# Channel mix: gate and value products with the tokens on the partitions of the result

## The chip, the cores and the metric

The program runs on one core of a Trainium2 chip. The metric is the device time of the whole launch in microseconds. The kernel before has a median of 728.1 us over three runs (726.97 to 728.19).

## The reference, cut to what matters

x has 4096 tokens of width 256. After a layer norm (xn) two parts are added: an RWKV layer, and a mixture of 8 experts of which each token uses 2.

```
h = layer_norm(x1, ln2);  hh = time_shift(h)          # x1: after the time mix
kk = (h * cm_mk + hh * (1 - cm_mk)) @ Wkey.T           # 256 -> 1024
kv = silu(kk) @ Wval.T                                 # "value", 1024 -> 256
sr = sigmoid((h * cm_mr + hh * (1 - cm_mr)) @ Wcr.T)   # "gate", 256 -> 256
x  = x1 + sr * kv
out = x0 + x + sum over 8 experts of w_e * (silu(xn @ w1.T) * (xn @ w3.T)) @ w2.T
```

## The kernel before

The program has two stages. The **mix stage** (about 0 to 406 us) computes the RWKV layer in 8 blocks of 512 tokens and prepares the experts. The **expert stage** runs 71 tiles of 128 (token, expert) pairs and adds their results into the output by indirect DMAs of GpSimd.

Each engine has its own list of steps, written out by hand; semaphores tie them. After a start written out step by step, a loop over passes p = 2 to 9 serves several blocks at once: block a = p gets its output product and second norm, block c = p-1 its channel mix (gate, keys, values), block f = p-2 the end of it (`gated`, `finished`), block n = p+1 its first products, and expert e = p-1 is split into two fp16 halves and stored to DRAM. A pass begins on TensorE (PE) with `out_product`.

Two kinds of product stand side by side. Most (`product`, line 1458) have features on the partitions of the result: weights are stationary, 512 tokens move, and weight and activation are each split into a high and a low F32R part, so that one product is three matmuls. The parts of an activation come from ScalarE (`high`, line 655) and VectorE (`low`, line 1088). `out_product` (line 1506) has tokens on the partitions: 128 tokens of `av` are stationary, 256 columns of `wout` move, in plain fp32. The trace shows each fp32 matmul as two instructions, so its 8 matmuls are 16 rows.

The channel mix of a block, in the order in which it is passed on:
- VectorE mixes the input of the gate (`mix_cr`) and of the keys (`mix_ck`) into the one buffer `mixf_vc`; each is split into `chi` and `clo`.
- PE: `gate_product`, 4 weight tiles x 3 = 12 F32R matmuls of 512 columns into banks 6 and 7. ScalarE takes its tanh (`gates`, line 705). Banks 6 and 7 are then used by `keys`, whose first step waits for that tanh.
- PE: `keys` 0 to 7; ScalarE takes the silu of each (`key`, line 714); PE: `values` 0 to 7 (line 1547), each 2 fp32 matmuls of 512 columns into banks 0 and 1.
- VectorE `gated` (line 1185): uu = (tanh + 1) * value. It has features on partitions.
- PE `gated_turn` (line 1526), in the next pass behind `gate_product`: 8 transposes bring uu to tokens on partitions. VectorE `finished` (line 1191) adds it to the sum `xx`; SyncE (SP) stores that.

In pass 8 SP (`mix_io`) waits for `m_x2` of block 6, which `finished` signals, and stores that block. Only then does it issue the loads of the first six experts' weights (line 370, 12 DMAs of 768 KB). Behind them in the same list stand the stores of the last expert and the first transposing DMAs of the expert stage (line 415), without which PE can't begin that stage.

## Time and profile before

| what | us |
|---|---|
| median of three runs | 728.1 |
| the profiled execution, its own time | 730.14 |
| its span | 728.3 |
| PE busy | 668.3 (92%) |
| weight loads (PEld) busy | 423.8 (58%) |
| VectorE busy | 432.2 (59%) |
| ScalarE busy | 391.5 (54%) |

The page's busy shares are a mean over both stages. The chain of waits tells which engine sets the end; the windows by stage tell where PE is full; the timelines of PE, VectorE and ScalarE tell what the rare gaps of PE wait for. "Idle before" is the gap ahead of an instruction and its releaser. A matmul's listed duration contains its latency, so the rate of a stream is read from the chain, where the pieces do not overlap.

### The profile page before, as it was taken

How to read it: one execution, taken by the hardware profiler on the slowest of the kernel's cores; microseconds unless marked ns; L12 is line 12 of the kernel's file. 1: busy time of each engine (PE TensorE's matmuls, PEld its weight loads, DVE VectorE, ACT ScalarE, POOL GpSimd, SP SyncE). 2: the span in 40 equal slices, each digit the busy share in tenths (PEclk: the TensorE clock that was granted, in tenths of full speed). 3: DMA queues.
4: the chain of work that ended last, by engine and by line, in shares of the span. 5: the costliest groups of instructions: out<-in, count | busy, mean ns of one | idle time of the engine just before them, and what ended most of it. 6: DMA issues, size and time to landing. Idle time of an engine off the chain costs nothing.

```text
span 728.3 us, 11555 instructions
## 1 busy us (share of the span) xinstructions
PE 668.3 (92%) x3274; PEld 423.8 (58%) x3275; DVE 432.2 (59%) x761; ACT 391.5 (54%) x617; POOL 308.8 (42%) x293
## 2 busy tenths in 40 slices
PE   2899999999999999999999688999999999999980
PEld 2465676667777676775666244555655655565550
DVE  6799698786978778677485143444444444444420
ACT  3556765876747577574645044454545445454530
POOL 6342000000017878670500015566666676666532
PEclk9999999999999999999999899999999999999995
DMA  8633114123051520604349999899999999999952
GB/s 315 226 117 123 52 34 173 58 109 152 1 230 30 201 62 2 241 21 178 116 184 399 350 219 136 147 175 157 174 146 181 156 172 168 159 173 152 160 89 26
DMA packets 156442, 108.51 MB, mean 149 GB/s; under 512 B 119568, under 2 KB 148496, under 8 KB 155120
## 3 DMA queue, kind: packets, MB, share of 16 engines
q1 hardware_dynamic: 140432, 89.17, 45.6%
q0 software_dynamic: 15680, 18.69, 18.0%
q8 instruction: 19, 0.31, 0.2%
q14 instruction: 23, 0.19, 0.1%
q10 hardware_dynamic: 288, 0.15, 0.1%
HBM read 49.51 MB, written 30.55 MB: 110 GB/s over the span
## 4 chain that ended last, share of the span: by engine, by line
PE 81%; DMA 7%; ACT 4%; DVE 3%; issue 3%; POOL 1%; POOLq 0%; ACTq 0%; DVEq 0%
PE ps L1458 23%; PE ps L1688 23%; PE ps L1547 13%; PE ps L1699 12%; DMA out<-yb,slot_to 4%; PE ps L1506 4%; PE ps L1420 2%; PE ps L1436 2%; DMA xt<-xs 2%; PE ps L1557 1%; DMA htr<-hs 1%; PE ps L1526 1%; ACT ht L646 1%; DMA x<-x_in 0%; DVE flo L1088 0%
## 5 line engine op out<-in xcount | busy, mean ns | idle before, releaser
L1688 PE MATMUL ps<-ew,xt 128*128 x852 | 197.9, 384 | 4.5 <-DMA xt<-xs 4.5
L550 POOL DMA_INDIRECT out<-yb,slot_to x71 | 112.7, 1588 | 125.3 <-DMA out<-yb,slot_to 72.7
L1688 PEld LDWEIGHTS ps<-ew,xt 128*128 128x128 f16 x852 | 83.9, 99 | 92.9 <-issue 8.4
L1395 DVE SCALAR_TENSOR_TENSOR hh<-ps,gsc,sa 128x512 f32<-128x512 f32 x71 | 53.3, 751 | 139.2 <-ACT sa L873 130.1
L1699 PE MATMUL ps<-ew,htr 128*128 x852 | 105.8, 274 | 11.5 <-issue 6.6
L1547 PE MATMUL ps<-sk,wval 128*128 128x512 f32 x256 | 114.9, 593 | 0.0
L873 ACT ACTIVATE sa<-ps,unx 128x512 f32<-128x512 f32 x71 | 48.8, 687 | 122.7 <-PE ps L1688 122.7
L1699 PEld LDWEIGHTS ps<-ew,htr 128*128 128x128 f16 x852 | 79.9, 98 | 44.1 <-issue 29.1
L535 POOL DMA_INDIRECT xg<-xn_scratch,slot_from x71 | 74.2, 1045 | 61.6 <-DVE xs L1250 50.4
L505 POOL DMA_INDIRECT slot_scratch<-pay,slot x64 | 78.3, 1224 | 23.7 <-issue 19.5
L1547 PEld LDWEIGHTS ps<-sk,wval 128*128 128x128 f32 x256 | 47.8, 190 | 49.0 <-issue 46.1
L489 POOL TENSOR_SCALAR rstd<-mv 128x4 f32<-128x4 f32 x8 | 2.0, 251 | 168.7 <-DVE mv L1171 168.7
L1458 PE MATMUL ps<-chi,whi 128*128 128x512 f32 x160 | 69.8, 436 | 1.5 <-ACT tc L705 1.0
L1401 DVE TENSOR_TENSOR hs<-hh,hs 128x512 f16<-128x512 f32 x71 | 49.3, 695 | 29.3 <-ACT hs L880 29.1
L880 ACT ACTIVATE hs<-hh 128x512 f16<-128x512 f32 x71 | 44.7, 629 | 39.1 <-DVE hh L1395 35.8
L1458 PE MATMUL ps<-chi,wlo 128*128 128x512 f32 x160 | 63.2, 395 | 0.0
L1458 PE MATMUL ps<-clo,whi 128*128 128x512 f32 x160 | 63.2, 395 | 0.0
L714 ACT ACTIVATE sk<-ps 128x512 f32<-128x512 f32 x64 | 37.3, 599 | 30.0 <-PE ps L1458 30.0
L1458 PE MATMUL ps<-fhi,whi 128*128 128x512 f32 x96 | 40.5, 421 | 3.7 <-DVE flo L1088 3.6
L1458 PE MATMUL ps<-flo,whi 128*128 128x512 f32 x96 | 38.3, 399 | 0.0
L1458 PE MATMUL ps<-fhi,wlo 128*128 128x512 f32 x96 | 38.2, 398 | 0.0
L1458 PEld LDWEIGHTS ps<-chi,whi 128*128 128x128 f32 x160 | 30.2, 188 | 11.8 <-issue 3.9
(184 smaller groups left out, 961.6 us busy)
## 6 DMA issues: line engine op xcount, KB each, us to landing
stage<-wexp_in SPq DMA_DIRECT2D x8, 1536.0 KB, 9.8
ew<-ew_scratch SPq DMA_DIRECT2D x16, 768.0 KB, 10.7
ew_scratch<-ehi SPq DMA_DIRECT2D x8, 768.0 KB, 6.2
ew_scratch<-elo SPq DMA_DIRECT2D x8, 768.0 KB, 7.5
x<-x_in SPq DMA_DIRECT2D x8, 512.0 KB, 6.4
xx<-x_in SPq DMA_DIRECT2D x8, 512.0 KB, 4.0
out<-xx SPq DMA_DIRECT2D x8, 512.0 KB, 3.0
xn_scratch<-xq SPq DMA_DIRECT2D x6, 512.0 KB, 3.1
```

The lines of the kernel that those rows point to most:

```text
L505: pool.indirect_dma_start(out=slot_d, out_offset=rows_of(slot, i), in_=pay[:, 2 * i:2 * i + 2], in_offset=None).then_inc(*r_sc.one)
L535: pool.indirect_dma_start(out=xg[i % GR][:], out_offset=None, in_=xn_d, in_offset=rows_of(slot_from, i)).then_inc(*e_g[i % GR].one)
L550: pool.indirect_dma_start(out=out, out_offset=rows_of(slot_to, i), in_=yb[i % YR][:], in_offset=None, compute_op=ALU.add).then_inc(*e_add[ ...
L714: act.activation(sk[n % SK][:], ps[:, 6 + q % 2, :], ACT.Silu).then_inc(*m_sk.one)
L873: act.activation(sa[i % 2][:], ps[:, UP[i % 2][0], :], ACT.Silu, scale=unx[:, i:i + 1]).then_inc(*e_sa.one)
L880: act.activation(hs[i % 2][:, 0:F], hh[i % 2][:], ACT.Copy).then_inc(*e_hhi.one)
L1395: dve.scalar_tensor_tensor(hh[i % 2][:], ps[:, UP[i % 2][1], :], gsc[:, i:i + 1], sa[i % 2][:], ALU.mult, ALU.mult).then_inc(*e_h.one)
L1401: dve.tensor_tensor(hs[i % 2][:, F:2 * F], hh[i % 2][:], hs[i % 2][:, 0:F], ALU.subtract).then_inc(*e_hlo.one)
L1458: last = pe.matmul(ps[:, bank, :], ww[:, a:a + P], t[:, c, :], start=(c == 0 and i == 0), stop=(c == HC - 1 and i == 2))
L1547: last = pe.matmul(ps[:, m, :], wval[:, a:a + P], sk[(KQ * c + q) % SK][:], start=(q == 0), stop=(q == KQ - 1))
L1688: last = pe.matmul(ps[:, bank, :], xt[v % XR][:, t, :], ew[:, bass.ds(off + (part + w + c * F), F)], start=(c == 0 and n == 0), stop=(c == ...
L1699: last = pe.matmul(ps[:, DOWN[v % 4], 0:H], htr[v % HR][:, t, :], ew[:, bass.ds(off + (part + W2 + k * H), H)], start=(k == 0 and n == 0), ...
```

## The change

- `gate_product` gets the form of `out_product`: the mixed input, kept in plain fp32 in a buffer of its own (`cr`), is stationary 128 tokens at a time, 256 columns of `wcr` move; 8 fp32 matmuls. The steps `high_cr` and `low(CMR)` are gone. `wcr` is loaded by a DMA of its own; the second chunk of weights that is split into parts is 2048 columns instead of 2560.
- `values`: 128 tokens of the silu are stationary, 256 columns of `wval` move; 4 fp32 matmuls of 256 columns in place of 2 of 512.
- So tanh and value have tokens on partitions. `gated_turn` and its semaphore are gone; `finished` reads uu from SBUF.
- `mix_cr` now waits for the gate product of the block before (it reads `cr`); `mix_ck` no longer waits for `low(CMR)`. The gate waits for the mix itself. `out_product` and `gate_product` of block 0 wait for all three weight loads.

```diff
-        chi, clo = ([tensor(f"{n}{u}", [P, HC, BT], F32R) for u in range(2)] for n in ("chi", "clo"))
+        chi = tensor("chi", [P, HC, BT], F32R)
+        cr = tensor("cr", [P, HC, BT], F32)
+        clo = tensor("clo", [P, HC, BT], F32R)
+        wcr = tensor_at("wcr", [P, HC * H], F32, whi_at + 4 * WCR)
...
+            sp.dma_start(wcr[:], wmix[:, WCR:WKEY]).then_inc(*wv_ld.one)
...
             def mix_cr(a):
+                need(dve, m_cr, a)
+                mixed(CMR, a, h2t, cr)
+
+            def mix_ck(a):
                 if there(a + 1):
                     dve.wait_ge(*m_low[MV].at(a + 2))
                 else:
                     dve.wait_ge(*m_low[CMK].at(a))
-                mixed(CMR, a, h2t)
-
-            def mix_ck(a):
-                dve.wait_ge(*m_low[CMR].at(a + 1))
                 mixed(CMK, a, h2t)
...
             def finished(f):
 
-                dve.wait_ge(*m_utp.at(f + 1))
+                dve.wait_ge(*m_u.at(f + 1))
                 dve.wait_ge(*m_acc.at(f + 1))
-                dve.scalar_tensor_tensor(xx[f % 2][:], rows(0), 0.5, xx[f % 2][:], ALU.mult, ALU.add).then_inc(*m_x2.one)
+                turned = uu[:, :, :].rearrange("p b (j n) -> p (b j) n", n=H)
+                dve.scalar_tensor_tensor(xx[f % 2][:], turned, 0.5, xx[f % 2][:], ALU.mult, ALU.add).then_inc(*m_x2.one)
...
                 if there(a):
-                    low(CMR, a, clo[1], chi[1])
                     mix_ck(a)
                     summed(a)
...
-                pe.wait_ge(*m_low[CMR].at(c + 1))
+                pe.wait_ge(*m_mix[CMR].at(c + 1))
                 need(pe, m_sk, KQ * c)
-                product(6, WCR, H, 0, chi[1], clo[1])
-                product(7, WCR, H, 1, chi[1], clo[1]).then_inc(*m_cr.one)
-
-            def gated_turn(f):
-
-                pe.wait_ge(*m_u.at(f + 1))
                 for j in range(BJ):
-                    for c in range(HC):
-                        a = (j % 2) * H + c * P
-                        last = pe.transpose(ps[:, j // 2, a:a + P], uu[:, c, j * P:(j + 1) * P], id32[:])
-                last.then_inc(*m_utp.one)
+                    o = ps[:, 6 + j // 2, (j % 2) * H:(j % 2 + 1) * H]
+                    for k in range(HC):
+                        last = pe.matmul(o, cr[:, k, j * P:(j + 1) * P], wcr[:, k * H:(k + 1) * H],
+                                         start=(k == 0), stop=(k == HC - 1))
+                last.then_inc(*m_cr.one)
...
                 pe.wait_ge(*m_sk.at(KQ * c + q + 1))
-                for m in range(HC):
-                    a = q * H + m * P
-                    last = pe.matmul(ps[:, m, :], wval[:, a:a + P], sk[(KQ * c + q) % SK][:],
-                                     start=(q == 0), stop=(q == KQ - 1))
+                for j in range(BJ):
+                    last = pe.matmul(ps[:, j // 2, (j % 2) * H:(j % 2 + 1) * H], sk[(KQ * c + q) % SK][:, j * P:(j + 1) * P],
+                                     wval[:, q * H:(q + 1) * H], start=(q == 0 and j % 2 == 0),
+                                     stop=(q == KQ - 1 and j % 2 == 1))
                 last.then_inc(*m_val.one)
...
                 if there(c):
                     gate_product(c)
-                if there(f):
-                    gated_turn(f)
                 if there(n):
                     first_turn(n)
```

The order of PE at the start of pass 2, before: the last rows of the gate's 12 matmuls (chi_120 and clo_122 are the parts of its input), `gated_turn` (L1526), `first_turn` (L1420) and the first key rows.

```order
L1458 MATMUL ps<-chi_120,wlo 128x512
L1458 MATMUL ps<-chi_120,whi 128x512
L1458 MATMUL ps<-clo_122,whi 128x512
L1458 MATMUL ps<-chi_120,wlo 128x512
L1526 MATMUL ps<-id_49,uu 128x128 x8
L1420 MATMUL ps<-id_49,hn 128x128 x8
L1458 MATMUL ps<-chi_119,whi 128x512
```

The same place after the change, from the last step of `values` on: `out_product` (L1500), the gate (L1515), `first_turn` (L1414), the first key rows.

```order
L1536 MATMUL ps<-wval,sk_131 128x256 x4
L1500 MATMUL ps<-wout,av 128x256 x8
L1515 MATMUL ps<-wcr,cr 128x256 x8
L1414 MATMUL ps<-id_49,hn 128x128 x8
L1452 MATMUL ps<-chi,whi 128x512
L1452 MATMUL ps<-clo,whi 128x512
L1452 MATMUL ps<-chi,wlo 128x512
```

The gate is now one row of 8 matmuls of 256 columns, and nothing stands between it and `first_turn`.

VectorE at the end of pass 5, before. clo_122 is the low part of the gate's input, clo_121 that of the keys'; the three av rows are `weighted` and `received`, for the last of which PE's next `out_product` waits.

```order
L1218 SCALAR_TENSOR_TENSOR elo<-stage,scl,ehi 128x1024 x2
L1088 TENSOR_TENSOR clo_122<-mixf_vc,chi_120 128x1024
L1082 SCALAR_TENSOR_TENSOR mixf_vc<-dif,vec,h2t_146 128x512 x2
L1178 TENSOR_TENSOR xx_118<-xx_118,xn_141 128x1024
L1138 SCALAR_TENSOR_TENSOR av<-ps,e_138 128x1024
L1140 TENSOR_TENSOR av<-av,rb 128x1024
L1088 TENSOR_TENSOR clo_121<-mixf_vc,chi_119 128x1024
L1146 SCALAR_TENSOR_TENSOR av<-e_138,av 128x1024
```

The same place after the change.

```order
L1215 SCALAR_TENSOR_TENSOR elo<-stage,scl,ehi 128x1024 x2
L1079 SCALAR_TENSOR_TENSOR mixf_vc<-dif,vec,h2t_145 128x512 x2
L1175 TENSOR_TENSOR xx_118<-xx_118,xn_140 128x1024
L1135 SCALAR_TENSOR_TENSOR av<-ps,e_137 128x1024
L1137 TENSOR_TENSOR av<-av,rb 128x1024
L1085 TENSOR_TENSOR clo<-mixf_vc,chi 128x1024
L1143 SCALAR_TENSOR_TENSOR av<-e_137,av 128x1024
```

One row of 1024 elements is gone ahead of `received`, and the mix for the keys no longer stands behind it.

ScalarE near the end of pass 6, before: the load of the routing table, the high part of the gate's input, two silus, and the two exponentials that `weighted` needs.

```order
L603 DMA tabs<-slot_scratch 128x142
L655 ACTIVATE chi_120<-mixf_vc 128x1024
L714 ACTIVATE sk_131<-ps 128x512
L714 ACTIVATE sk_132<-ps 128x512
L692 ACT_TABLE_LOAD
L692 ACTIVATE rb<-e_138 128x1024
L693 ACTIVATE e_138<-e_138 128x1024
```

The same place after the change.

```order
L608 DMA tabs<-slot_scratch 128x142
L715 ACTIVATE sk_130<-ps 128x512
L715 ACTIVATE sk_131<-ps 128x512
L693 ACT_TABLE_LOAD
L693 ACTIVATE rb<-e_137 128x1024
L694 ACTIVATE e_137<-e_137 128x1024
```

The high part of the gate's input is gone ahead of the exponentials.

## Rows read from the trace of the kernel before

**Rows 1.** The page's chain that ended last, shares by engine and line.

```profile
PE ps L1458 23%; PE ps L1688 23%; PE ps L1547 13%; PE ps L1699 12%; DMA out<-yb,slot_to 4%; PE ps L1506 4%; PE ps L1420 2%; PE ps L1436 2%; DMA xt<-xs 2%; PE ps L1557 1%; DMA htr<-hs 1%; PE ps L1526 1%; ACT ht L646 1%; DMA x<-x_in 0%; DVE flo L1088 0%
```

**Rows 2.** Windows by stage: length, busy us (count) by engine, PE clock, DMA share, GB/s.

```profile
207.40:250.70 43.30, 43.30 (x181) 30.72 (x181) 34.61 (x56) 29.46 (x39) 26.45 (x24) 1.00 0.32 118
...
397.00:412.90 15.90, 10.07 (x30) 4.66 (x28) 5.72 (x8) 2.65 (x7) 2.50 (x2) 0.97 1.05 390
```

**Rows 3.** Groups of PE instructions by form: busy us, mean ns | idle before.

```profile
L1547 PE MATMUL ps<-sk,wval 128*128 128x512 f32 x256 | 114.9, 593 | 0.0
...
L1506 PE MATMUL ps<-wout,av 128*128 128x256 f32 x128 | 29.3, 382 | 1.8 <-DVE av L1146 1.8
```

**Rows 4.** Weight loads of the output product, columns as in rows 3.

```profile
L1506 PEld LDWEIGHTS ps<-wout,av 128*128 128x128 f32 x128 | 24.0, 190 | 8.2 <-DVE av L1146 3.4 <-issue 1.9
```

**Rows 5.** Chain of waits, the pass from 207.39: start us, us, what.

```profile
207.39 3.45 PE ps L1506 x16
210.84 2.79 PE ps L1458 x12
213.64 0.87 PE ps L1526 x8
214.51 0.87 PE ps L1420 x8
...
243.85 6.87 PE ps L1547 x16
```

**Rows 6.** Chain of waits, 375 to 428 us.

```profile
375.56 2.79 PE ps L1458 x12
...
378.38 1.04 ACT tc L705
...
379.55 5.81 PE ps L1458 x24
...
399.80 12.95 DMA xt<-xs
...
421.22 6.74 DMA htr<-hs
```

**Rows 7.** PE timeline, instructions that waited: start us, us, what, [idle before].

```profile
141.73 1.09 PE L1420 MATMUL ps<-id,hn 128*128 128x128 f32 x8 [1.12 <-ACT hn L634]
...
295.79 3.72 PE L1506 MATMUL ps<-wout,av 128*128 128x256 f32 x16 [0.85 <-DVE av L1146]
...
340.27 3.72 PE L1506 MATMUL ps<-wout,av 128*128 128x256 f32 x16 [0.90 <-DVE av L1146]
```

**Rows 8.** DVE timeline: start us, us, what; start of pass 4, end of pass 5.

```profile
207.49 1.22 DVE L1185 SCALAR_TENSOR_TENSOR uu<-tc,ps 128x1024 f32<-128x1024 f32 x1 [1.64 <-issue]
...
287.27 1.22 DVE L1088 TENSOR_TENSOR clo<-mixf_vc,chi 128x1024 fp32r<-128x1024 f32 x1
...
293.38 1.22 DVE L1088 TENSOR_TENSOR clo<-mixf_vc,chi 128x1024 fp32r<-128x1024 f32 x1
294.52 1.22 DVE L1146 SCALAR_TENSOR_TENSOR av<-e,av 128x1024 f32<-128x1024 f32 x1
```

**Rows 9.** ACT timeline, near the end of pass 6.

```profile
330.08 1.06 ACT L655 ACTIVATE chi<-mixf_vc 128x1024 fp32r<-128x1024 f32 x1 [2.74 <-DMA slot_scratch<-pay,slot]
```

**Rows 10.** DVE timeline, 375 to 381 us.

```profile
375.15 1.23 DVE L1088 TENSOR_TENSOR clo<-mixf_vc,chi 128x1024 fp32r<-128x1024 f32 x1
376.30 1.21 DVE L1185 SCALAR_TENSOR_TENSOR uu<-tc,ps 128x1024 f32<-128x1024 f32 x1
...
379.65 1.23 DVE L1191 SCALAR_TENSOR_TENSOR xx<-ps,xx 128x1024 f32<-128x1024 f32 x1
```

**Rows 11.** DMA issue of SP that starts loading expert weights.

```profile
381.49 6.93 SPq L370 DMA_DIRECT2D ew<-ew_scratch  x12
```

**Rows 12.** Short windows, columns as in rows 2.

```profile
378.00:380.00 2.00, 1.67 (x12) 1.32 (x11) 1.79 (x7) 1.03 (x1) 0.00 (x0) 1.00 0.94 399
380.00:382.00 2.00, 2.00 (x11) 1.61 (x10) 0.88 (x1) 0.60 (x1) 0.00 (x0) 1.00 0.30 122
```

## What the change will do to the time

> **What bounds the kernel now.** I read the page's chain of waits first: its largest lines are PE's matmuls of the mix stage (L1458, L1547, L1506) and of the expert stage (L1688, L1699) [rows 1]. The change touches the mix stage alone. The windows by stage say how full PE is there: in the pass from 207.4 to 250.7 us it is busy for 43.30 of 43.30 us, at a granted clock of 1.00, while VectorE and ScalarE are busy for 34.6 and 29.5 [rows 2]. So each us of PE added or saved in a pass moves the pass, and work taken from the other two counts only where PE waits for them. PE's timeline shows such places: 1.12 us at 141.73 for ScalarE, and two waits of `out_product` for VectorE's `received`, 0.85 us at 295.79 and 0.90 at 340.27 [rows 7]. Then I looked at how the mix stage hands over. Between 397.0 and 412.9 PE is busy for 10.07 of 15.9 us, but the DMA share is 1.05 at 390 GB/s [rows 2]: the first transposes of the expert stage, issued at 399.80, land only after 12.95 us [rows 6]. In front of them stand the expert weights, 9.4 MB, whose issue begins at 381.49 [rows 11]. In 380 to 382 the DMA share is only 0.30 [rows 12], so this block of transfers starts when it is released and runs full from there. Its release is `finished` of block 6, which starts at 379.65 and takes 1.23 us [rows 10]. PE's end of the mix stage has some 7 us of slack against it. The term to find is therefore the shift of that one instruction, not the shift of PE's end.
>
> **The gate product, PE.** Before: 12 F32R matmuls, 2.79 us. The new form is that of `out_product` just ahead of it: 8 fp32 matmuls as 16 instructions, 3.45 us [rows 5]. That is +0.66 us for each block, 7 times up to the release (blocks 0 to 6), +4.6 us. The eighth lies behind the release and in the slack.
>
> **The value products, PE.** Before, 16 instructions of 512 columns take 6.87 us [rows 5], 0.429 each. `out_product` has 0.2156 for one of 256 columns. A block has 32 and will have 64: 13.74 against 13.80 us, +0.06 a block, +0.4 for seven. The weight loads double, from 32 to 64 a block; each takes 190 ns [rows 4] and fits under a matmul of 215, as the 3.45 us for 16 pairs shows.
>
> By the Trainium skill, page "TensorE: Matmul & The Clock Gate", section "The mechanism", weight loads overlap with running matmuls only when their row groups differ; these loads fill all the rows of the array. By that, 16 pairs of 190 and 215 ns would take 6.5 us and not the 3.45 of rows 5, so the trace disagrees; what it would make of the change is the third rival.
>
> **The turn, PE.** `gated_turn` goes: 0.87 us [rows 5], six times up to the release (passes 2 to 7). What is late next is the tanh of the gate. In pass 8, where no other work stood behind the turn, PE ended the gate at 378.35 (375.56 + 2.79), the tanh ran 378.38 to 379.42, and the keys started at 379.55 [rows 6]: 1.20 us from the gate's end to the keys is the floor. In passes 2 to 6 two turns of 0.87 covered it (1.74); now one does, and 0.33 us of waiting comes in. So the turn gives back 0.54 in each of these five passes, 2.7 us. In pass 7 there is no `first_turn`; the turn was hidden in the 1.20 us and its removal gives nothing. Sum for PE up to the release: 4.6 + 0.4 - 2.7 = +2.3 us.
>
> **Work taken from VectorE and ScalarE.** One low part of 1.22 us and one high part of 1.06 a block [rows 8, 9]. In pass 5, VectorE runs without a gap from 287.27 to the end of `received` at 295.74, and PE waits for that. Without the row at 287.27 all behind it, spaced 1.14, comes earlier by 1.14; the wait was 0.85 and is gone, if only by 0.3 us. In pass 6 ScalarE is held for 2.74 us by the routing scatter and then starts at 330.08 with the gate's high part [rows 9]; the exponentials that `weighted` needs move up by about 1 us, against a wait of 0.90. `received` follows VectorE's own rows, which lose 1.22 as well, so this one goes too, by some 0.2 us. After a wait `out_product` also takes 3.72 instead of 3.45 [rows 5, 7], its first weight load being bare. Gain: 0.85 + 0.90 + 2 x 0.27 = 2.3 us. The wait at 141.73 stays: it ends a chain of ScalarE that starts at the first key of its pass and holds none of the removed instructions.
>
> **The release.** PE's shift at the end of the values of block 6 is then +2.3 - 2.3 = 0. VectorE's `gated` started at 376.30, held up by the low part for the keys that ran from 375.15 [rows 10]; in pass 4 it starts 0.10 us after PE is done (207.49 against 207.39) [rows 5, 8]. In pass 8 that would be 375.66. The low part comes earlier by the removed 1.22 us, so I take the full 0.64. The small scale steps and `finished` follow on VectorE without a gap, and the turn that they had to wait for is gone. **The release comes 0.6 us earlier.**
>
> **The rest costs nothing.** `wcr` is 256 KB, but the staged chunk is 256 KB smaller, and PE reaches `out_product` of block 0 long after wval is in; the cover is that time, and without it the cost would be that of one small issue, 0.6 us by the 6.93 that SP takes for twelve larger ones [rows 11]. `finished` reads SBUF: rows of its shape take 1.22 from SBUF (`received`) and 1.23 from PSUM (`finished` now) [rows 8, 10]. The wait of `mix_cr` for the gate of the block before is met half a pass ahead. Nothing queues behind it.
>
> Sum: profiled span 728.3 and 1.8 us around it (730.14) give 729.5; the median of the runs is 2.0 below the profiled execution, so on their scale **727.5 us** (728.1 - 0.6).
>
> **Bounds of what the trace doesn't show.** The new wait of 0.33 could be 0 (if the tanh came early) or 0.87 (nothing gained by the turn): five times, -1.7 to +2.7 us. The two waits that vanish could stay: +2.3. The `gated` start could stay at its old offset: +0.6. I take the middle value of each because rows show it in the same place. Weight loads under values: 0 by the rows, 190 ns each if bare.
>
> **Rivals.**
> 1. *The waits move and do not go (slower).* If `received` is still late in passes 5 and 6, because its margins are only 0.2 to 0.3 us and the chain in front comes from ScalarE or from GpSimd's scatter, the whole PE cost stands: -0.6 + 2.3 + 0.6 = +2.3 us, 730.4. It decides when the margin is used up. For it: the margins are thin, and the wait of 2.74 us [rows 9] is no work of VectorE or ScalarE. Against: both lists get shorter exactly ahead of the late instruction.
> 2. *The relief reaches further (faster).* If the wait of 1.12 us at 141.73 goes too, and the tanh wait is half, it is -0.6 - 1.1 - 0.8 = -2.5 us, 725.6. Against: no removed instruction lies in that chain.
> 3. *Weight loads are bare (slower).* 512 loads of values and 128 of the gate at 190 ns are 121.6 us; less the 7 us of slack, 728.1 - 0.6 + 115 = 842. The trace speaks against it with 128 instructions of the same form, beside the 256 of values now [rows 3]. The skill's rule above is this case.
> 4. *Other transfers set the start.* If the stores and the staged load issued at about 372 us are what holds the expert weights, PE's and VectorE's gains end in a wait for DMA and nothing moves: 728.1. For it: from 378 to 380 the DMA engines are still at 0.94. Against: they then fall to 0.30 before the release [rows 12].
>
> **How the numbers follow.** A difference of 0.2% (1.5 us) is about what a measurement of this kernel can tell from none. Forecast 0.50, with a range of its own of 726.2 to 729.2; rival 1 0.18; rival 2 0.15; rival 3 0.03; rival 4 0.14. Faster by over 0.2% (below 726.6) is rival 2 and a tenth of the forecast with its bound of -1.7: 0.22. Slower (above 729.6) is rival 1, rival 3 and little else: 0.21. Within: 0.57. The range leaves out rival 3 and the far ends of rivals 1 and 2: 725.6 to 730.6.
>
> **What will show it.** The gate's piece in the chain at 3.4 to 3.5 us with 16 instructions and values at 0.43 us per four instructions of two loads each (right), or over 0.5 (rival 3). Keys starting 1.2 us after the gate's end, about 0.3 us of it idle behind `first_turn`. No wait of `out_product` for VectorE in passes 6 and 7, or still one (rival 1). The first expert weight load at about 380.9 us and the first expert matmul at about 412.3. The forecast falls if that load moves by more than 1.5 us, or if it moves and the first expert matmul does not.

## The result, and the profile after

The changed kernel takes 730.02 us (median of 8 runs, 729.53 to 731.02) beside 727.39 us for the kernel before on the same chip: ratio 1.0039, 95% interval 1.0025 to 1.0052. It is slower by 2.6 us; the forecast was 727.5, 0.6 us faster. Two more sets of runs of the changed kernel gave 1.0028 each.

The page of the changed kernel: busy time by engine, then the chain's shares by line.

```profile
PE 667.9 (92%) x3498; PEld 471.8 (65%) x3499; DVE 421.5 (58%) x753; ACT 383.9 (53%) x609; POOL 311.0 (43%) x293
...
PE ps L1676 23%; PE ps L1452 16%; PE ps L1687 12%; PE ps L1536 10%; PE ps L1500 4%; DMA out<-yb,slot_to 3%; DMA ew<-ew_scratch 3%; PE ps L1515 3%; POOL slot_scratch L510 2%; PE ps L1430 2%; PE ps L1414 2%; PE ps L1547 1%; DMA htr<-hs 1%; ACT tc L706 1%; SPq L375 1%
```

PE is busy for as long as before, while VectorE and ScalarE are 10.7 and 7.6 us less busy, and weight loads rise by 48 us. New in the chain are `ACT tc`, the tanh, and `POOL slot_scratch`, the routing scatter (2%); both come back below. The chain of waits in pass 4 (start us, us, what) shows where it stands, to be held against [rows 5]:

```profile
207.52 3.45 PE ps L1500 x16
210.97 3.47 PE ps L1515 x16
214.46 1.03 ACT tc L706
215.50 0.14 issue
215.63 5.89 PE ps L1452 x24
...
244.45 6.91 PE ps L1536 x32
```

The gate takes 3.47 us (forecast 3.45), a block's values 6.91 for every 32 instructions (forecast 13.80 for 64). The keys, L1452 x24, take 5.89 us. In the kernel before, where nothing made them wait, the same pass had

```profile
215.38 5.65 PE ps L1458 x24
```

The 0.24 us more goes with the wait: behind it the first weight load (0.19 us, at 215.60) has no running matmul to hide under. In passes 3 and 5 it is 5.80 and 5.81 us against 5.58. PE's timeline (start us, us, what, [idle before]) has this wait in every pass, to be held against [rows 7]:

```profile
171.64 0.47 PE L1452 MATMUL ps<-chi,whi 128*128 128x512 f32 x1 [0.33 <-ACT tc L706]
...
215.63 0.47 PE L1452 MATMUL ps<-chi,whi 128*128 128x512 f32 x1 [0.34 <-ACT tc L706]
...
340.48 3.72 PE L1500 MATMUL ps<-wout,av 128*128 128x256 f32 x16 [0.62 <-DVE av L1143]
...
348.86 0.47 PE L1452 MATMUL ps<-chi,whi 128*128 128x512 f32 x1 [1.21 <-ACT tc L706]
```

It is 0.31 to 0.34 us in passes 2 to 6 and 1.21 in passes 7 and 8. The wait of `out_product` at 295.79 is gone; that at 340.27 has shrunk from 0.90 to 0.62 only (0.52 and 0.41 in the two other profiles of the changed kernel).

VectorE at the hand-over, to be held against [rows 10]:

```profile
374.75 1.23 DVE L1085 TENSOR_TENSOR clo<-mixf_vc,chi 128x1024 fp32r<-128x1024 f32 x1
376.61 1.22 DVE L1181 SCALAR_TENSOR_TENSOR uu<-tc,ps 128x1024 f32<-128x1024 f32 x1 [0.64 <-PE ps L1536]
...
379.97 1.23 DVE L1188 SCALAR_TENSOR_TENSOR xx<-uu,xx 128x1024 f32<-128x1024 f32 x1
```

`gated` now waits 0.64 us for PE, no longer for the low part. The release (end of the last row) is at 381.20.

**Pass by pass.** The `out_product` of block 0 started at 41.30 us in that profile and at 42.26 in that of the kernel before, so the passes are compared between the first repeat of the kernel before (e1) and the third set of the changed kernel (e15), where it starts at 42.32 and 41.90. The columns run from one start of `out_product` to the next; block 6's values end at 374.89 and 376.88.

| from the start of `out_product` | p1 | p2 | p3 | p4 | p5 | p6 | p7, to the end of the values |
|---|---|---|---|---|---|---|---|
| before, us | 43.72 | 44.71 | 43.53 | 43.33 | 45.24 | 44.54 | 35.28 |
| after, us | 44.66 | 45.17 | 44.02 | 43.86 | 44.60 | 44.45 | 36.03 |
| difference | +0.94 | +0.46 | +0.49 | +0.53 | -0.64 | -0.09 | +0.75 |
| as predicted | +0.72 | +0.18 | +0.18 | +0.18 | -0.67 | -0.99 | +0.45 |

The last row is the prediction's terms laid into the passes (a wait ahead of `out_product` counts to the pass it ends, the bare load behind it to the next). The sum is +2.4 us where the prediction has 0. Pass 1 is the least sure part of it: it took 43.7 to 44.5 us in five profiles with no edit ahead of it (the kernel before, e1, e2, e3, e9) and 44.5 to 44.7 in the changed kernel, while the passes behind it repeat within 0.1 us, the changed kernel's pass 6 within 0.2. Passes 2 to 7 alone are 1.5 us longer where the prediction has 0.7 us less, and this gap of 2.2 us is the one to explain.

### The profile page after: what moved, and what is told of

It is laid out like the page before. It is cut to its first block, busy times and chain, and to the rows that moved or that the text cites. A ratio compares the mean times of both kernels' runs of the same rounds, so it can differ in the third digit from the quotient of the medians.

```text
span 728.1 us, 11982 instructions
## 1 busy us (share of the span) xinstructions
PE 667.9 (92%) x3498; PEld 471.8 (65%) x3499; DVE 421.5 (58%) x753; ACT 383.9 (53%) x609; POOL 311.0 (43%) x293
## 4 chain that ended last, share of the span: by engine, by line
PE 73%; DMA 8%; ACT 5%; issue 5%; DVE 4%; POOL 3%; SPq 1%; POOLq 0%; ACTq 0%; DVEq 0%
PE ps L1676 23%; PE ps L1452 16%; PE ps L1687 12%; PE ps L1536 10%; PE ps L1500 4%; DMA out<-yb,slot_to 3%; DMA ew<-ew_scratch 3%; PE ps L1515 3%; POOL slot_scratch L510 2%; PE ps L1430 2%; PE ps L1414 2%; PE ps L1547 1%; DMA htr<-hs 1%; ACT tc L706 1%; SPq L375 1%
## 5 line engine op out<-in xcount | busy, mean ns | idle before, releaser
L1536 PE MATMUL ps<-wval,sk 128*128 128x256 f32 x512 | 115.4, 379 | 0.0
L1536 PEld LDWEIGHTS ps<-wval,sk 128*128 128x128 f32 x512 | 96.5, 190 | 13.6
L540 POOL DMA_INDIRECT xg<-xn_scratch,slot_from x71 | 75.0, 1056 | 62.2 <-DVE xs L1247 51.3
L510 POOL DMA_INDIRECT slot_scratch<-pay,slot x64 | 75.3, 1177 | 22.1 <-issue 19.5
L494 POOL TENSOR_SCALAR rstd<-mv 128x4 f32<-128x4 f32 x8 | 6.4, 798 | 170.4 <-DVE mv L1168 170.4
L877 ACT ACTIVATE hs<-hh 128x512 f16<-128x512 f32 x71 | 44.7, 629 | 38.1 <-DVE hh L1389 35.2
L1452 PE MATMUL ps<-chi,whi 128*128 128x512 f32 x128 | 53.6, 419 | 4.4 <-ACT tc L706 4.4
L1452 PE MATMUL ps<-chi,wlo 128*128 128x512 f32 x128 | 50.5, 394 | 0.0
L1452 PE MATMUL ps<-clo,whi 128*128 128x512 f32 x128 | 50.4, 394 | 0.0
L1452 PE MATMUL ps<-fhi,whi 128*128 128x512 f32 x96 | 39.8, 415 | 3.7 <-DVE flo L1085 3.6
L1452 PE MATMUL ps<-flo,whi 128*128 128x512 f32 x96 | 38.2, 398 | 0.0
L706 ACT ACTIVATE tc<-ps 128x1024 f32<-128x1024 f32 x8 | 8.2, 1024 | 56.8 <-PE ps L1515 56.8
L1452 PE MATMUL ps<-fhi,wlo 128*128 128x512 f32 x96 | 38.1, 397 | 0.0
## 6 DMA issues: line engine op xcount, KB each, us to landing
ew<-ew_scratch SPq DMA_DIRECT2D x16, 768.0 KB, 10.7
```

Of the source, the lines that this page charges most:

```text
L510: pool.indirect_dma_start(out=slot_d, out_offset=rows_of(slot, i), in_=pay[:, 2 * i:2 * i + 2], in_offset=None).then_inc(*r_sc.one)
L540: pool.indirect_dma_start(out=xg[i % GR][:], out_offset=None, in_=xn_d, in_offset=rows_of(slot_from, i)).then_inc(*e_g[i % GR].one)
L877: act.activation(hs[i % 2][:, 0:F], hh[i % 2][:], ACT.Copy).then_inc(*e_hhi.one)
L1452: last = pe.matmul(ps[:, bank, :], ww[:, a:a + P], t[:, c, :], start=(c == 0 and i == 0), stop=(c == HC - 1 and i == 2))
L1536: last = pe.matmul(ps[:, j // 2, (j % 2) * H:(j % 2 + 1) * H], sk[(KQ * c + q) % SK][:, j * P:(j + 1) * P], wval[:, q * H:(q + 1) * H], st ...
```

## The experiments

Times are medians, each beside the kernel before on the same chip. "Release" is the end of `finished` of block 6, "first product" the first matmul of the expert stage, "first add" the first indirect DMA into the output, all from the one profile of each run. A difference of under 1 us between two of these decides nothing: in four profiles with no edit ahead of the release (the kernel before, e1, e3, e9) it is at 380.05 to 380.88.

| run | kernel | us | ratio to before, 95% | release | first product | first add |
|---|---|---|---|---|---|---|
| e1 | before again | 727.08 | 1.0012 (0.9998 to 1.0026) | 380.23 | 412.25 | 430.43 |
| e2 | before, release late | 729.36 | 1.0039 (1.0022 to 1.0056) | 382.94 | 416.25 | 434.25 |
| e3 | before, low parts late | 727.33 | 1.0008 (0.9992 to 1.0024) | 380.57 | 412.70 | 431.93 |
| e9 | before, low parts later | 726.64 | 0.9996 (0.9982 to 1.0010) | 380.05 | 414.82 | 431.45 |
| e5 | after again | 729.01 | 1.0028 (1.0014 to 1.0043) | 381.72 | 415.13 | 433.14 |
| e15 | after, third | 729.04 | 1.0028 (1.0012 to 1.0044) | 381.56 | 414.89 | 433.30 |
| e4 | after, turn back | 728.80 | 1.0034 (1.0022 to 1.0045) | 382.19 | 415.63 | 432.88 |
| e12 | old gate form, rest new | 725.49 | 0.9992 (0.9976 to 1.0008) | 378.86 | 412.18 | 428.70 |
| e14 | after, old values form | 728.67 | 1.0020 (1.0005 to 1.0034) | 380.32 | 413.83 | 431.36 |
| e6 | after, finish early | 728.11 | 1.0017 (0.9998 to 1.0036) | 379.57 | 413.34 | 431.40 |
| e7 | after, gate first | 737.86 | 1.0148 (1.0122 to 1.0173) | 388.73 | 422.36 | 440.84 |
| e8 | gate first, finish early | 734.33 | 1.0097 (1.0072 to 1.0122) | 384.41 | 419.22 | 437.55 |
| e10 | after, tanh in halves | 723.98 | 0.9964 (0.9952 to 0.9976) | 376.96 | 410.21 | 428.29 |
| e16 | e10 + finish early | 724.92 | 0.9968 (0.9954 to 0.9982) | 376.26 | 410.35 | 429.10 |
| e11 | e16 + scatter 27, 27, 10 | 721.94 | 0.9939 (0.9924 to 0.9955) | 374.83 | 408.82 | 426.75 |
| e18 | e11 again | 722.98 | 0.9950 (0.9933 to 0.9967) | 375.00 | 408.73 | 427.52 |
| e13 | before, scatter 27, 27, 10 | 725.66 | 0.9986 (0.9970 to 1.0003) | 378.55 | 410.62 | 429.45 |
| e17 | e13 + tanh in halves | 725.13 | 0.9971 (0.9955 to 0.9987) | 377.62 | 409.83 | 428.64 |

### What the hand-over costs: e1, e2, e3, e9

e1 is the kernel before, unchanged.

> The kernel before, unchanged, profiled once more. Both theories: the passes of the mix stage repeat within 0.1 us each. If the profile on which the prediction rests was an execution with a late expert stage (its own time 730.1 against a median of 727.4), the new one has the first expert matmul within 1 us of 412.9 and a span 1 to 3 us shorter.

Passes 2 to 6 repeat within 0.1 us. Pass 1 does not (43.7 against 44.5 us), and the span is 5.1 us shorter at a first product only 0.7 us earlier.

e2, e3 and e9 put idle steps on VectorE: four ahead of `finished` of block 6, or four and ten ahead of the last expert's low parts.

```diff
# e2, in finished (e3 and e9: idle_steps(4), idle_steps(10) ahead of expert_low in pass 8)
+                if f == NB - 2:
+                    idle_steps(4)
```

> The kernel before with four idle steps of 512 elements on VectorE (some 0.6 us each, 2.5 us together) just ahead of the finishing step of block 6, so that the loads of the first six experts are released 2.5 us later and PE's own work stays. Theory of the prediction (the released transfers set the start of the expert stage): first expert matmul 2.5 us later, time +2.5 us. Rival (the first transposes of the expert stage, behind the store of the last expert, set it): within 0.5 us of the kernel before.

> The kernel before with the same four idle steps (2.5 us) on VectorE ahead of the low parts of the last expert in pass 8, so that its store and the first transposes are issued 2.5 us later and the release of the first six experts stays. Theory of the prediction: hidden, within 0.5 us of the kernel before. Rival: first expert matmul 2.5 us later, time +2.5 us.

> The kernel before, with ten idle steps on VectorE (each an addition on a 128x512 buffer) ahead of the last expert's low parts in pass 8. The release of the residual buffer, which stands ahead of them, is untouched; what moves is what VectorE issues later, and with it the input and issue of the transposing transfers. Theory A, only the release sets the start of the expert stage: release within 0.3 us of the repeated kernel before, first expert product within 0.5 us, time up by at most 0.5 us. Rival B, the issue of the transposes sets the start too, and the 1.3 us that kernels of the changed kind take more from the release to the first expert product come from their later issue: first expert product 1 to 3 us later at an unchanged release, time up by the same.

e2 moves the release by 2.7 us and the time by 2.4: the release does set the end. e3 alone is a weak test, since VectorE had nearly 2 us of idle time there. e9 is the better one. SP's timeline of e9, then PE's (same columns):

```profile
403.81 8.87 SPq L415 DMA_TRANSPOSE xt<-xs  x4
```

```profile
414.82 12.96 PE L1694 MATMUL ps<-ew,xt 128*128 x48 [7.20 <-DMA xt<-xs]
428.30 1.50 PE L1705 MATMUL ps<-ew,htr 128*128 x12 [0.52 <-issue]
```

Its transposes were issued 4.7 us later than in e1 (399.14) and the first expert product came 2.6 us later, yet the time is not changed. In e1 the same place had a second wait, which e9 has not:

```profile
426.56 1.50 PE L1699 MATMUL ps<-ew,htr 128*128 x12 [1.78 <-DMA htr<-hs]
```

So a later first product is partly given back by waits behind it. The first add is the better gauge (+1.0 us in e9), and the prediction's own gauge, the first expert matmul, was a poor one. The changed kernel issues its transposes at 401.44 to 401.95, some 2 us later than the kernel before; e9 issues them later still and loses nothing, so their issue is not where the change loses its time.

### The terms of the sum: e4, e5, e12, e14, e15

e5 and e15 are the changed kernel again.

> The changed kernel, unchanged, profiled once more on the chip on which the next three run. Its time 0.35 to 0.4% above the kernel before (+2.6 us); keys again 1.2 us after the gate's end with a first matmul of 0.47 us, and the first expert matmul 13 to 14 us after the first transpose of the expert stage is issued.

> The changed kernel a third time, beside the others of this call. Time 728.7 to 730.0, 0.28 to 0.39% above the kernel before. From the release to the first addition of the expert stage its two profiles so far show 52.4 and 51.4 us, those of the kernel before and its like 50.2 to 51.4. Theory A, the difference is chance: 51.4 or less here. Rival B, the changed kernel also loses some 1 us there: 51.8 to 52.5.

e4 puts the eight transposes back behind the gate product, their result unused.

```diff
+                if there(f):
+                    idle_turn(f)      # 8 transposes of uu, as gated_turn
```

> The changed kernel with eight idle transposes on PE put back where the turn of the gated output stood (their result is overwritten). If PE waits for the gate's tanh in its place, 0.33 us plus a bare first weight load of 0.25, a pass 2 to 6 gets longer by only 0.87 - 0.58 = 0.3 us, passes 7 and 8 by nothing: +1.5 us over the changed kernel. By the prediction's 0.33 alone: 0.54 a pass, +2.7 us. If the turn's removal had given its full time: 0.87 a pass, +6 us.

The chain of waits of e4, pass 4: the tanh is out of it, and the keys take their old time.

```profile
208.38 3.45 PE ps L1500 x16
211.84 3.45 PE ps L1515 x16
217.04 5.64 PE ps L1452 x24
```

By the rows the turn's removal bought 0.87 - 0.34 - 0.24 = 0.29 us a pass, and passes 2 to 5 of e4 are longer by 0.3 each (44.35 against 44.02 us in pass 3, 44.14 against 43.86 in pass 4). The expected +1.5 us does not show in the time, which is no worse than the changed kernel's (1.0034 against 1.0028 to 1.0039): the release is 0.5 to 1.0 us later, and the wait of `out_product` at 340 is hidden. Either way, removing 0.87 us of PE work a pass bought very little.

e12 keeps the new values and has no turn, but the gate is in the old form (12 F32R matmuls). The layout of its output is not the reference's.

> The kernel before with the new form of the value product and without the turn of the gated output, but with the gate product as before (fp32 halves at the fast rate, 512 columns). The layout of its output is not the reference's. It isolates the gate's form: gate product back to about 2.79 us a block from 3.45. Theory A: seven gate products cost the changed kernel 4.6 us on the path, so this one ends 3 to 5 us under the changed kernel and 1 to 2 us under the kernel before. Rival B, the passes are held by other waits (the low part ahead of the gated step, the scatter): the gate term is hidden for the most part, and this kernel is within 1.5 us of the changed one.

Its chain has `209.45`, 2.79 us for the gate. It is 0.36 to 0.47% (2.6 to 3.4 us) under the changed kernel, and not clear of the kernel before. Of the 4.6 us some are hidden, since the high and low parts are back and `out_product` waits again, 0.80 and 0.81 us at 293.95 and 338.22.

e14 has the old form of the values alone, in the changed kernel; its output's layout too is not the reference's.

> The changed kernel with the value products in their old form (two matmuls of 512 columns a step, not four of 256). The gated product then multiplies tiles of different layout, so the output's layout is not the reference's. It isolates the term that the prediction put at 0.06 us a block, 0.4 us in all. Theory A, that term is right: values 6.87 us a block instead of 6.91 to 6.93, time within 0.7 us of the changed kernel. Rival B, the doubled weight loads (64 instead of 32 a block) cost more than the chain shows, and part of what the changed kernel loses comes from here: time 1.5 to 2.5 us under the changed kernel.

Its chain has 6.87 us for 16 of them, and passes 2 to 5 are shorter by 0.06 to 0.17 us each, so the term is nearer 0.1 us a block than the 0.06 predicted. Its time is 0.4 us under e15. Its release is 1.2 us sooner, of which 0.6 is the shorter pass 6, where the wait of `out_product` is gone; little of this reaches the time. The doubled weight loads are no large part of the loss.

### The tanh wait: e10, e7, e8

e10 takes the tanh in two halves, a bank each, so that the first keys wait for bank 6 alone. (The cut below leaves out PE's second signal and the counts of those who wait for it.)

```diff
-                act.activation(tc[:], ps[:, 6:8, :], ACT.Tanh, scale=0.5).then_inc(*m_tc.one)
+                for h in range(2):
+                    act.wait_ge(*m_cr.at(2 * b + h + 1))
+                    act.activation(tc[:, h, :], ps[:, 6 + h, :], ACT.Tanh, scale=0.5).then_inc(*m_tc.one)
```

> The changed kernel, with the gate's tanh taken in two halves, a bank of PSUM each, so that the first half of the keys waits for one bank alone. Theory A, the wait ahead of the keys (0.33 us) and the bare first weight load behind it (0.24 us) are what the prediction missed: both go, about 0.57 us in each of passes 2 to 6, and up to 1.45 us in passes 7 and 8, so the release comes 3 to 4 us sooner than in the changed kernel and the time falls by 2 to 4 us, to the kernel before's or 1 us under it. Rival B, the time is held by the output waits and by what the transfers do at the release: the passes get shorter, the GpSimd scatter's wait in pass 7 grows by as much, and the time falls by under 1 us. What counts against both: the second tanh has a fixed cost of its own on ScalarE (some 0.2 us), and the second half of the keys waits for it.

Chain of waits of e10, pass 4, and ScalarE's timeline there:

```profile
206.44 3.45 PE ps L1501 x16
209.89 3.45 PE ps L1516 x16
213.34 0.87 PE ps L1415 x8
214.22 5.64 PE ps L1453 x24
```

```profile
211.71 0.60 ACT L707 ACTIVATE tc<-ps 128x512 f32<-128x512 f32 x1 [6.48 <-PE ps L1516]
213.38 0.61 ACT L707 ACTIVATE tc<-ps 128x512 f32<-128x512 f32 x1 [1.07 <-PE ps L1516]
```

The first half runs beneath the second half of the gate. No wait for `tc` is left in any pass, the keys take 5.64 us, and the release is 4.2 to 4.8 us sooner than in the changed kernel. The time turns from 0.28 to 0.39% over the kernel before to 0.36% under it. So it is the uncovered tanh that turns the change into a loss. The gain is larger than that loss, since the halves also remove waits that the kernel before has too: 0.34 us in pass 1, and in passes 7 and 8 the 1.20 us from the gate to the keys, part of it covered by the turn. What such waits are worth in the old forms, e17 and e13 below say by their ratios, with intervals that overlap: 1.1 us, beside 4.7 here.

e7 tried another cover: the gate product ahead of `out_product`. e8 adds the early finish (below).

```diff
-                if there(a):
-                    out_product(a)
                 if there(c):
                     gate_product(c)
+                if there(a):
+                    out_product(a)
```

> The changed kernel with PE's gate product ahead of the output product in passes 2 to 8, so that 3.45 us of other work lies under the gate's tanh. If the waits for the tanh are what the changed kernel pays: 0.33 + 0.25 us less in each of passes 2 to 6 and 1.2 + 0.25 in passes 7 and 8, and no wait of the output product for VectorE: -4.3 to -6 us against the changed kernel up to the transposes' issue, then held at the release: -4 us in time. If VectorE's residual, now 3.45 us later, becomes the bound: no gain or a loss up to 3 us a pass.

> Both edits. Release and transposes' issue both earlier, so neither holds the other back: -5 to -7 us against the changed kernel, that is -3 to -4 us against the kernel before. If one of the two orders costs elsewhere: not better than the gate-first kernel.

PE's timeline of e7, pass 4:

```profile
208.45 3.62 PE L1515 MATMUL ps<-wcr,cr 128*128 128x256 f32 x16
211.91 3.62 PE L1500 MATMUL ps<-wout,av 128*128 128x256 f32 x16
216.93 1.06 PE L1414 MATMUL ps<-id,hn 128*128 128x128 f32 x8 [1.41 <-DVE xn L1157]
```

A miss. The gate product was itself the cover for VectorE's `residual` behind `out_product`, on which the first turn waits. The tanh wait went, a longer one came. Passes 2 to 5 are longer than in e15 by 1.0 to 1.7 us each. Pass 6 is longer by 5.3: there ScalarE waits 10.94 us for the routing scatter (3.28 to 3.49 in the changed kernel), and PE 2.93 for ScalarE. e8 gives back 2.5 of those.

### The wait in pass 6, and GpSimd: e6, e16, e11, e13, e17, e18

ScalarE's timeline near the end of pass 6 of the changed kernel ([rows 9] before), and VectorE's:

```profile
331.24 1.09 ACT L715 ACTIVATE sk<-ps 128x512 f32<-128x512 f32 x2 [3.49 <-DMA slot_scratch<-pay,slot]
```

```profile
335.68 1.22 DVE L1135 SCALAR_TENSOR_TENSOR av<-ps,e 128x1024 f32<-128x1024 f32 x1 [3.99 <-ACT e L694]
```

VectorE idles 3.99 us for ScalarE, and ScalarE 3.49 for the routing scatter. The work taken from both is real and useless here: the scatter ends later. Its last DMA is issued at 327.58, before at 327.18, and takes longer to land; the chain of waits of the changed kernel has

```profile
327.58 3.21 DMA slot_scratch<-pay,slot
```

and the load that waits for it is issued at 330.81, before at 329.62. So the end of the scatter moved by 1.2 us, of which 0.4 is its issue and 0.8 the longer landing (2.4 us before). Against the start of the pass it is 0.9 to 1.1 us in all three profiles of the changed kernel. One part has a cause in the rows. GpSimd's timeline near 303 us, first the kernel before, then the changed one:

```profile
302.72 0.23 POOL L489 TENSOR_SCALAR rstd<-mv 128x4 f32<-128x4 f32 x1 [4.89 <-DVE mv L1171]
...
305.08 1.08 POOL L505 DMA_INDIRECT slot_scratch<-pay,slot  x1 [0.46 <-issue]
```

```profile
302.67 1.11 POOL L494 TENSOR_SCALAR rstd<-mv 128x4 f32<-128x4 f32 x1 [5.08 <-DVE mv L1168]
...
305.90 1.08 POOL L510 DMA_INDIRECT slot_scratch<-pay,slot  x1 [0.46 <-issue]
```

A step of four elements takes 1.11 us instead of 0.23. VectorE's `finished`, before and after:

```profile
303.20 1.23 DVE L1191 SCALAR_TENSOR_TENSOR xx<-ps,xx 128x1024 f32<-128x1024 f32 x1 [0.57 <-PE ps L1526]
```

```profile
302.50 1.19 DVE L1188 SCALAR_TENSOR_TENSOR xx<-uu,xx 128x1024 f32<-128x1024 f32 x1
```

It no longer waits for a turn, so it starts just before GpSimd's step, and it now reads two SBUF tensors; GpSimd's step ends 0.09 us after it. In the kernel before the step was over at 302.95, ahead of `finished`; the 128x4 step behind it (L494, 1.04 us) ran beside `finished` reading PSUM and took no longer than in the changed kernel, 1.04. The change brought both the earlier start and the second SBUF input; no run has one without the other. The Trainium skill, page "GPSIMD Engine Reference", section "Specifications", says that GpSimd shares its SBUF interfaces with VectorE and contends with VectorE instructions that have two SBUF inputs; page "SBUF — State Buffer", section "SBUF: two separate sides", adds that the loser is held for the whole instruction. These rows agree.

The chain of waits of the changed kernel goes through this step, from VectorE's norm to the scatter and on to the `out_product` that waits. It delays the start of the scatter by 0.8 us (305.08 to 305.90), of which 0.4 is left at its last issue. The longer landing is not explained by it, and stays open: e14 has the step of 1.11 us too, yet its last part lands in 2.4 us and its `out_product` does not wait, while e16 has the step at 0.23 us and a landing of 3.2.

e6 moves `finished` ahead of the second norm, right behind `gated`:

```diff
                 if there(f):
                     gated(f)
+                    finished(f)
...
-                if there(f):
-                    finished(f)
```

> The changed kernel with VectorE's finishing step moved from behind the second norm's sums to right behind the gated product, into VectorE's idle time at the start of a pass; it needs no turn any more. In pass 8 that puts it ahead of the small scale steps: the release of the first six experts comes 2.2 us earlier. If the release alone sets the start of the expert stage: first expert matmul 2.2 us earlier, time -2.2 us against the changed kernel. If in the changed kernel the issue of the first transposes (some 13 us before their landing) is what comes last, tied to PE's progress in pass 8: at most -0.5 us. GpSimd's first step of the second norm, 0.8 us on average in the changed kernel and 0.25 before, returns to 0.25 in both cases, since the finishing step no longer runs beside it.

GpSimd's step is 0.23 us again (group mean 286 ns, in the changed kernel 798) and the wait of `out_product` in pass 7 is gone:

```profile
304.04 0.23 POOL L494 TENSOR_SCALAR rstd<-mv 128x4 f32<-128x4 f32 x1 [6.30 <-DVE mv L1168]
```

The release comes 2.1 us sooner, the time falls by 0.9 only. With the tanh already in halves the same edit brings nothing:

> The changed kernel with the tanh in two halves and the finishing step ahead of the routing work, but the scatter's parts as before. The tanh halves alone gave 0.36% under the kernel before, all three edits 0.61%. Theory A, the gains of the early finish (release 2.1 us sooner, but only 0.9 us in time) and of the scatter add up: this one 0.45 to 0.52% under the kernel before. Rival B, the early finish is worth nothing once the tanh is split, since the transfers at the release are full anyway: 0.36%, and the scatter's parts carry the rest.

e16 against e10 is 0.9968 against 0.9964. One reason is in pass 2, which is 45.88 us long in e16 and 44.61 in e10 (45.87 in e6, 45.17 in e15). There VectorE's list is full, with the steps of the routing ahead of `residual`, so the early `finished` pushes `residual` back by its 1.2 us, and PE's first turn waits for it:

```profile
126.39 1.06 PE L1414 MATMUL ps<-id,hn 128*128 128x128 f32 x8 [1.08 <-DVE xn L1158]
```

So the edit brings `finished` forward by 2 us in pass 8 and costs 1.3 us in pass 2, and e16's release is only 0.7 us sooner than e10's. e11 and e18 pay this too; an early finish from pass 3 on was not tried. A second reason may lie behind the release. In e16, e11 and e18 the first add comes 51.9 to 52.8 us after it, in e10 51.3, in the seven of the kind before 50.2 to 51.4. That an earlier release meets transfers issued ahead of it, the fourth rival as a partial effect, would fit, but e6 (51.8) is no longer than the changed kernel (51.4 to 52.4), and these are single profiles: it is not shown.

e11 adds the scatter's parts as 27, 27 and 10, so that little of it is left in pass 6; e13 does that to the kernel before.

```diff
-            PUT = 24
+            PUT = 27
```

> The changed kernel, with the tanh in two halves, with the finishing step of a block ahead of the routing work on VectorE, and with the routing scatter's parts laid 27, 27 and 10 over passes 4 to 6, so that GpSimd's scatter in pass 6 is short. Theory A, the passes' own waits and the release set the time: both gains add, release some 5 us sooner than in the changed kernel, time 3 to 5 us under it, that is 1 to 3 us under the kernel before. Rival B, once the release is early, the transfers still under way (the store of the blocks, the staging) hold the experts' weights: release earlier by 5 us, first expert product by no more than 2.5 us, time 1 to 2.5 us under the changed kernel.

> The kernel before, with the routing scatter's parts laid 27, 27 and 10 over passes 4 to 6 instead of 24, 24 and 16. It asks how much of the gain of the combined kernel has nothing to do with the new forms. Theory A, the wait ahead of the output product of pass 7 (0.6 to 0.9 us) is the scatter's: it goes, time down by 0.5 to 1 us (0 to 0.15%), so the new forms with the tanh in halves and the early finish are still 3.5 us better. Rival B, it gives as much as in the combined kernel (2 us). Its profile is also one more of the kind before, for the stretch from the release to the first addition of the expert stage (50.2 to 51.4 us so far).

e11 is 0.61% under the kernel before (4.7 us by the medians). No wait for `av` or `tc` is left in its mix stage. The same number brings the kernel before about 0.9 us, with an interval that reaches no change.

e17 gives the old forms both edits that they allow, e18 repeats e11 beside it.

> The kernel before with the same two small edits that its forms allow: the scatter's parts as 27, 27 and 10, and the tanh in two halves. Theory A, in the old form the tanh is hidden beneath the two groups of turns but in three places (0.34 us and a bare weight load each, passes 1, 7 and 8, two of them ahead of the release): the edits give the scatter's 1 us and 0.8 to 1.2 us more, 724.5 to 725.3 on the scale where the kernel before has 726.6. Then the new forms with the same edits (721.9) are 2.5 to 3.5 us better, and what made the change slower was the uncovered tanh. Rival B, the edits do as much for the old forms as for the new (down by 4 to 5 us): then the new forms gain nothing of themselves.

> The combined kernel again (new forms, tanh in halves, early finish, scatter 27, 27 and 10), beside the old forms with the edits that they allow, on one chip. Theory A: 0.5 to 0.7% under the kernel before, as in its first run (0.61%), and 2.5 to 3.5 us under its partner. Rival B: within 1 us of its partner.

By their ratios e18 is 0.21% under e17 (1.5 us; by the medians 2.15), and e11, which ran on another chip, 0.32%. That is less than the 2.5 to 3.5 us expected, and the intervals overlap a little. So once the tanh is covered the new forms seem to be worth some 2 us, if anything. Of the swing from the changed kernel to the best one, 6 to 7 us, e10's cover alone brings 4.7.

## Why the prediction was wrong, step by step

- **What bounds the kernel**: right. PE in the passes, then the release; e2 shows it (+2.7 us gives +2.4).
- **Gate product, +0.66 us**: right, 3.45 to 3.47 us. e12 gives back 2.6 to 3.4 of the 4.6 us.
- **Values, +0.06 us**: near (6.91 against 6.87); by e14's passes about 0.1.
- **Bare weight loads (third rival)**: did not happen; 64 loads of 190 ns lie under the values.
- **The turn, net 0.54 us in each of passes 2 to 6**: the size was wrong. The new wait was 0.31 to 0.34 as worked out, but a wait also bares the first weight load of the keys: 5.89 against 5.65, 0.24 us. The prediction counted exactly this for `out_product` (0.27) and left it out here. Net 0.30 us a pass; five times 0.24 is 1.2 us. e4 and e10 show both parts.
- **The wait at 295.79**: right, gone, as pass 5's -0.64 us shows.
- **The wait at 340.27**: wrong, 0.41 to 0.62 us of it stayed, and with it the bare load of 0.27. The step took a high part off ScalarE's list and moved what is behind it up by 1 us, as if the scatter stood still. But ScalarE waited for the scatter, and that ended some 1 us later: the exponential that was to move up from 333.43 stands at 333.64. Of this 0.4 us is the step that GpSimd does beside `finished`; for the rest, the longer landing, no run shows the cause. The first rival named the scatter as the risk. Cost 0.7 to 0.9 us; the wait is absent in e6 and e11, and in e14 too.
- **Pass 1**: 0.9 us longer in the pair against 0.72 predicted, but its own spread is 0.8; nothing follows from it.
- Together 1.9 us for the paired profiles (1.2 + 0.41 + 0.27), of the 2.2 between the predicted and the measured sum of passes 2 to 7. The values' term and the spread of the passes are as large as what is left.
- **The wait at 141.73 (second rival)**: stayed, as predicted, 1.09 us at 141.34.
- **The release, -0.6 us relative to PE**: right, `gated` starts 0.1 us behind PE. With PE later by 2.0 us in the paired profiles the release is later by 1.3.
- **`finished` from SBUF costs nothing**: right for VectorE (1.19 to 1.23 us), wrong for GpSimd beside it (0.88 us on one step).
- **From the release to the end, unchanged**: not settled. The time is 2.0 to 2.6 us longer at a release 0.3 to 1.7 us later (381.20 to 381.72 against 380.05 to 380.88). To the first add the three profiles of the changed kernel need 51.4 to 52.4 us, the seven of the kind before 50.2 to 51.4; but e4, e10, e12 and e14, with most of the change, need 49.8 to 51.3. About 0.8 us may be lost there, or it is the spread of single profiles, which for one kernel is 2 us and more in the whole time. So the 1.9 us above are shown, and the remaining 1.3 of the 3.2 us between forecast and time are open.

## What to carry to other kernels

When work between a product and its reader goes, look at what it covered, and price the wait that comes in with the bare weight load behind it (0.33 + 0.24 us here, against 0.87 removed). Shortening a list ahead of a late step helps only if that list is what is late: ask what the engine waits for, not only what it does. A step moved forward on a full list pushes back what stood there: read the list in every pass, the first ones too, before moving it in all of them (the early finish gained in pass 8 and lost 1.3 us in pass 2). A post-processing step that waits for a whole product can often be cut by bank, so that half of it runs under the other half; here that turned +0.3% into -0.36%.

## What the runs showed of the hardware

A GpSimd step of 128x4 elements took 1.11 us instead of 0.23 beside a VectorE instruction with two SBUF inputs, and 0.23 again where that was moved away (e6). Another 128x4 step took 1.04 us both beside `finished` with one input from PSUM and without it. Behind a wait of PE the first of a row of matmuls also shows its weight load: 24 F32R matmuls took 5.89 instead of 5.65 us, 16 fp32 ones 3.72 instead of 3.45. The tanh of 128x1024 takes 1.03 us and two of 128x512 take 0.60 and 0.61, so the split costs ScalarE 0.18 us.
